# Eight row buffers instead of four in an expert loop, and one set of eight semaphores for two layers

## The chip, the cores and the metric

The kernel runs on one core of a Trainium2 chip. The metric is the device time of one execution in microseconds (us). Before the change it is 607.91 us, the median of three runs (606.37 to 610.05).

The core has five engines that run their own instruction streams and meet at semaphores: TensorE (PE; its weight loads are listed apart as PEld), VectorE (DVE), ScalarE (ACT), GpSimd (POOL) and SyncE (SP), which here only issues DMAs. Row and result transfers go through DMA queues: those of SP appear as q1, those of POOL as q0.

## What is computed

Two transformer layers on 2048 tokens of width 256 (8 sequences of 256). Cut to what matters:

```python
x = x + L0_attn(layernorm(x), ...)
x = x + L0_ffn(layernorm(x), ...)
x = x + L1_attn(layernorm(x), ...)
x = x + L1_ffn(layernorm(x), ...)

def L1_ffn(hidden, ...):                       # 32 experts, 4 of them for each token
    scores = sqrt(softplus(flat @ router_w.T))
    _, idx = top_k(scores + expert_bias, 4)
    topv = scores at idx, divided by their sum
    for e in range(32):
        g = clip(flat @ gate_w[e].T, -7, 7); u = clip(flat @ up_w[e].T, -7, 7)
        out += probs[:, e] * ((silu(g) * u) @ down_w[e].T)
    return out + the same with one shared expert for every token
```

## The kernel before

The front computes layer 0's projections, then come layer 0's attention, a middle stretch (output projection, layer 0's feed-forward, layer 1's projections), layer 1's attention with the router beside it, and from about 446 us the expert loop.

**Rows by expert.** POOL scatters each token's normalized row four times into a DRAM table ordered by expert (`rows_by_expert`). A row has 260 numbers: 256 of the token and 4 tags that say which pick of which token it is. The table is worked on in blocks of 128 rows of one expert; the inputs need 79 blocks, and the loops run over 80, in ten passes of eight (`TURNS`). The first eight blocks (`FIRST`) are written out, the others run in loops over the passes, each engine with its own loop.

**One block b** goes through these steps:
- SP loads its rows, 130 KB, into row buffer b mod 4 (`load_block`, L758 to L761). From block 4 on it first waits until the tags of block b - 4 have been read (`dest_read` at least b - 3, L760).
- PE waits for the load (`xb_loaded`, L1718) and transposes the rows with two matmuls (L1720). ACT copies the result to SBUF (L1230).
- PE multiplies with the gate and up weights (four matmuls, L1731); DVE clips (L2285) and multiplies (L2290), and then reads the tags from the row buffer (`read_tags`, L2304), which is the last use of that buffer. ACT makes the tanh (L1235), DVE the hidden values (L2298).
- PE transposes the hidden values (L1738), ACT copies them (L1247), PE multiplies with the down weights (L1742), and ACT copies the result to one of four result buffers (L1241).
- DVE works out from the tags where each row goes (L2309, L2316), and POOL stores the 128 results with an indirect DMA (L982) into `results_by_rank`. The fourth next block waits for that store twice: DVE before L2316 and ACT before L1241 (`y_stored`).

**The order on PE** is written out by hand. In step s it does: transposes of block s (L1720), gate and up of block s - 1 (L1731), down of block s - 3 (L1742), hidden transposes of block s - 2 (L1738). So a late load of block s holds back three other blocks that are under way. At the head of each pass PE reads the expert numbers of the pass into registers (L1724). DVE reads the tags of block s - 1 in its step s.

**Behind the loop** SP loads the results back by rank (`load_results`, L614): four ranks of 2 MB. The loads of rank 3 wait until the blocks of experts 0 to 28 are stored (74 blocks with these inputs), those of the next ranks for 75 and 76 blocks, and rank 0 for all. PE and DVE then weigh and add them (L1794, L2374), and SP writes the output (L794, L796).

**The parts.** In both layers the projected queries and keys are cut into three bfloat16 parts, kept in eight slots and stored to DRAM by SP (`save_front`, `save_middle`). Layer 0 has 16 such stores, two a slot, layer 1 has 12. Semaphore `saved[n][slot]` of layer n counts the stores of a slot by 16, and `wait_saved` waits for them before a slot is written again or the parts are loaded in their stacked form.

Of the kernel before, what the change touches and what calls it, by code (L numbers as in the profile page):

```python
# [16 lines left out]
P = 128  # L17
SEQS, SEQ, D = 8, 256, 256
# [21 lines left out]
EXPERTS, INNER, TOPK = 32, 128, 4  # L40
XW = D + TOPK
TAG = 16384.0
MASKED = -1.0e30
BLOCKS = -(-(TOKENS * TOPK + EXPERTS * (P - 1)) // P)
TURNS = 8
BLOCKS += -BLOCKS % TURNS
FEWEST = TOKENS * TOPK // P // TURNS
LEADING = 2 * TILES // TURNS + 1
FIRST = 8
# [11 lines left out]
SLOTS, RESTS = 8, 4  # L61
# [14 lines left out]
SPLIT0 = [j for j in JOBS0 if j[1][0] in "QK"]  # L76
# [160 lines left out]
def two_block_kernel(nc, x_in, wqkv0, wproj, bproj, wffn, debias, wdown, center, slope,  # L237
                     wqkv1, bq1, bk1, bv1, router, ebias, wexp_in, out):
    ctx = ExitStack()
    with ctx:  # L240
# [18 lines left out]
        V1_AT = CTX_AT + TILES * XW  # L259
        arena = sb("arena", [P, END_AT])  # L260
# [11 lines left out]
        parts0 = part_slots((RING_AT_F, LAND + TILES * D))  # L272
# [34 lines left out]
        ident = sb("ident", [P, P])  # L307
# [24 lines left out]
        parts = part_slots((PARTS_AT + HALF_PARTS + RESTS_SIZE, PARTS_AT))  # L332
# [15 lines left out]
        pvs_all = sb("pvs", [P, 4 * XW])  # L348
# [37 lines left out]
        tagb, pad, valid = (cut(exps, 4 * CHUNK + i * BLOCKS, BLOCKS) for i in range(3))  # L386
        experts = cut(arena, ONE_AT, EXPERTS * EW)
        mT = [cut(pvs_all, i * CHUNK, CHUNK)[0:MW, :] for i in range(2)]
        xb = cut(pvs_all, 0, 4 * XW, "p (b d) -> p b d", b=4)
        wr = sb("wr", [P, KD, EXPERTS])  # L390
        ebb = sb("ebb", [P, EXPERTS])
        iota32 = sb("iota32", [P, EXPERTS])
# [2 lines left out]
        tag4 = sb("tag4", [P, 4, TOPK])  # L395
# [31 lines left out]
        bank = [cut(banks, 512 * i, 512) for i in range(8)]  # L427
# [31 lines left out]
        hi_ready = [sem(f"hi_ready{n}") for n in range(2)]  # L459
        mid_ready = [sem(f"mid_ready{n}") for n in range(2)]  # L460
        low_ready = [sem(f"low_ready{n}") for n in range(2)]
        saved = [[sem(f"saved{n}_{i}") for i in range(SLOTS)] for n in range(2)]
        stacked = [[sem(f"stacked{n}_{c}") for c in range(CHUNKS)] for n in range(2)]
        unit_ready = [sem(f"unit_ready{n}") for n in range(2)]
        unit_done = [sem(f"unit_done{n}") for n in range(2)]
# [37 lines left out]
        dest_read = sem("dest_read")  # L503
# [12 lines left out]
        shid_ready = sem("shid_ready")  # L516
        sdown_ready = sem("sdown_ready")
        sdown_added = sem("sdown_added")
        xb_loaded = [sem(f"xb_loaded{i}") for i in range(4)]
        xb_turned = sem("xb_turned")  # L520
        xbT_copied = sem("xbT_copied")
        gu_ready = sem("gu_ready")
# [21 lines left out]
        def xs_rows(first):  # L544

            return xs[bass.ds(first, P), :]

        def block_trips(eng):

            eng.wait_ge(blocks_ready, 2)  # L550
            return eng.value_load(trips_i[0:1, 1:2], min_val=0, max_val=BLOCKS // TURNS - FEWEST) + FEWEST

# [41 lines left out]
        def wait_saved(eng, n, jobs):  # L594

            for j in jobs:
                eng.wait_ge(saved[n][j % SLOTS], (j // SLOTS + 1) * 16)

        def wait_maxima(eng, n, b):
            if n == 0:  # L600
# [33 lines left out]
        def _(sp):  # L634
# [23 lines left out]
            def save_front(c):  # L658
                for j in range(4 * c, 4 * c + 4):
                    sp.wait_ge(low_ready[0], j + 1)  # L660
                    sp.dma_start(scratch[0][c, :, j % 4 * P:(j % 4 + 1) * P, :].rearrange("a r t -> r a t"),
                                 parts0[j % SLOTS]).then_inc(saved[0][j % SLOTS], 16)

            def stack_front(c):
                wait_saved(sp, 0, range(4 * c, 4 * c + 4))
# [21 lines left out]
            def save_middle(c):  # L687
                for j in range(3 * c, 3 * c + 3):
                    kind = SPLIT1[j][1]
                    row = (0, P, D)[("Q0", "Q1", "K0").index(kind)]  # L690
                    rows = GROUPS * HD if kind == "K0" else P
                    sp.wait_ge(low_ready[1], j + 1)
                    sp.dma_start(scratch[1][c, :, row:row + rows, :].rearrange("a r t -> r a t"),
                                 parts[j % SLOTS][0:rows]).then_inc(saved[1][j % SLOTS], 16)

            def stack_middle(c):
                wait_saved(sp, 1, range(3 * c, 3 * c + 3))
# [59 lines left out]

            def load_block(start, b, q, again):  # L758
                if again:
                    sp.wait_ge(dest_read, b - 3)  # L760
                sp.dma_start(xb[:, q, :], xs_rows(start)).then_inc(xb_loaded[q], 16)  # L761

            sp.wait_ge(blocks_ready, 1)
            needs = [sp.alloc_register(f"need{i}") for i in range(4)]
            for group in range(FIRST // 4):
                first = first_of(group)
                for need, value in zip(needs, first[4:]):
                    sp.reg_alu(need, value, 3, ALU.bitwise_and)
                for j in range(4):
                    sp.wait_ge(picks_placed, needs[j])  # L770
                    load_block(first[j], 4 * group + j, j, group > 0)
            sp.wait_ge(picks_placed, 3)
            trips = block_trips(sp)
            with sp.Fori(FIRST // TURNS, trips) as i:
                starts = starts_of(TURNS * i, TURNS)
                for j in range(TURNS):
                    load_block(starts[j], TURNS * i + j, j % 4, True)
            sp.wait_ge(blocks_ready, 3)
            for n, k in enumerate(range(TOPK - 1, 0, -1)):
                at = (TOPK - 1 + n) * 4  # L780
                stored = [sp.value_load(stored_i[0:1, at + q:at + q + 1], min_val=(n + 1) * TOKENS // P * 4,
                                        max_val=BLOCKS * 4) for q in range(4)]
# [505 lines left out]
        def _(pe):  # L1288
# [427 lines left out]
            def turn_block(i, q):  # L1716
                p = q % 2
                pe.wait_ge(xb_loaded[q], i * 16 + 16)  # L1718
                for k in range(KD):
                    ins = pe.transpose(bank[p][:, k * P:(k + 1) * P], xb[:, q, k * P:(k + 1) * P], ident[:, :])  # L1720
                ins.then_inc(xb_turned, 1)

            def experts_of(first, size=8):
# [27 lines left out]
            def start_step(s, i, e, n, q, first=8):  # L1751
                turn_block(i, q)
                if first >= 1:
                    gate_up(s - 1, e[n - 1], 1 - q % 2)

            def blocks_of_pass(i, more):

                e = experts_of(TURNS * i - 4, TURNS + 4)
                by_4 = i * (TURNS // 4)
                finish_step(TURNS * i, e, 4, 0)  # L1760
                for j in range(1, TURNS):
                    start_step(TURNS * i + j, by_4 + j // 4, e, 4 + j, j % 4)
                    finish_step(TURNS * i + j, e, 4 + j, j % 2)
                if more:
                    start_step(TURNS * i + TURNS, by_4 + TURNS // 4, e, TURNS + 4, 0)

            e = experts_of(0)
            for s in range(8):
                start_step(s, s // 4, e, s, s % 4, s)
                finish_step(s, e, s, s % 2, s)  # L1770
            start_step(8, 2, e, 8, 0)
            trips = block_trips(pe)
            with pe.Fori(FIRST // TURNS, trips - 1) as i:
                blocks_of_pass(i, True)
# [1 line left out]
            end = trips * TURNS  # L1776
            e = experts_of(end - 8)
# [12 lines left out]
            for k in range(TOPK - 1, -1, -1):  # L1790
                for i, t in enumerate(PE_TILES):
# [3 lines left out]
                              start=False, stop=(k == 0), skip_group_check=True).then_inc(y_multiplied, 1)  # L1795
# [3 lines left out]
        def _(dve):  # L1799
# [208 lines left out]
            rows, upto, over, these = (cnt[i] for i in range(4))  # L2008
# [239 lines left out]
            for k in range(KD):  # L2248
# [4 lines left out]
                ins = dve.tensor_tensor(prod[:, k, NSEL * SELW + NSEL:FW].rearrange("p (n s) -> p n s", s=LORA),  # L2253
                                        upd_w[:, k], wdb[:, k].unsqueeze(2).broadcast_to([P, NSEL, LORA]), ALU.mult)
# [46 lines left out]
            def read_tags(b, q):  # L2301

                dve.wait_ge(xb_turned, b + 1)
                dve.tensor_tensor(tag4[:, q, :], xb[:, q, D:XW], tagb[:, bass.ds(b, 1)].broadcast_to([P, TOPK]),  # L2304
                                  ALU.subtract).then_inc(dest_read, 1)

            def find_nearest(b, q):
# [8 lines left out]
                dve.scalar_tensor_tensor(out=goes[:, q:q + 1], in0=near[:, q:q + 1], scalar=float(TOKENS * TOPK - 1),  # L2316
                                         in1=pad[:, bass.ds(b, 1)], op0=ALU.min, op1=ALU.max).then_inc(dest_ready, 1)

            def dve_step_moe(s, p, q, first=8, stored=None):
                clip(s - 1, 1 - p)  # L2320
                product(s - 1, 1 - p)
                read_tags(s - 1, (q - 1) % 4)
                if first >= 3:
                    find_nearest(s - 3, (q + 1) % 4)
                hidden(s - 1, 1 - p, first >= 3)
                if first >= 3:
                    find_rows(s - 3, (q + 1) % 4, stored)
# [11 lines left out]
            dve.wait_ge(experts_loaded, 16 * 9)  # L2339
            dve.wait_ge(shid_ready, TOKENS // CHUNK)  # L2340
            for b in range(1, TURNS * LEADING):
                dve_step_moe(b, b % 2, b % 4, b, stored=(b - 3) // 4 * 16 if b >= 7 else None)
                t, second = divmod(b - 1, 2)
                if t < TILES and second:
                    score_sum(t)
                elif t < TILES:
                    score_product(t)
# [6 lines left out]
            trips = block_trips(dve)  # L2354
            with dve.Fori(LEADING, trips) as i:
                for j in range(TURNS):
                    dve_step_moe(TURNS * i + j, j % 2, j % 4, stored=(i * (TURNS // 4) + (j - 3) // 4) * 16)
            end = trips * TURNS
            ended_4 = trips * (TURNS // 4)
            dve_step_moe(end, 0, 0, stored=(ended_4 - 1) * 16)  # L2360
            for j in range(2, 4):
                find_nearest(end - 4 + j, j)
                find_rows(end - 4 + j, j, (ended_4 - 1) * 16)
# [70 lines left out]
```

## Time and profile before

| | before |
|---|---|
| median of three runs | 607.91 us |
| lowest and highest | 606.37, 610.05 us |
| span of the profiled execution | 624.5 us |
| PE busy in the span | 550.5 us (88%) |
| DVE, ACT, POOL busy | 433.0, 346.5, 241.2 us |
| mean rate of DMA | 153 GB/s |

The profiled execution is one of its own: its span is 16.6 us longer than the median of the runs without a profile. All rows below are of that execution. Times in them count from the start of the span. A busy PE is a PE with a matmul under way; the matmuls overlap, so the distance between starts tells more than the busy time. The expert loop lies between 446 and 596 us, and its blocks can be told apart by the pairs of transposes on L1720.

### The profile page before, as it was taken

How to read it: one execution, taken by the hardware profiler on the slowest of the kernel's cores; microseconds unless marked ns; L12 is line 12 of the kernel's file. 1: busy time of each engine (PE TensorE's matmuls, PEld its weight loads, DVE VectorE, ACT ScalarE, POOL GpSimd, SP SyncE). 2: the span in 40 equal slices, each digit the busy share in tenths (PEclk: the TensorE clock that was granted, in tenths of full speed). 3: DMA queues.
4: the chain of work that ended last, by engine and by line, in shares of the span. 5: the costliest groups of instructions: out<-in, count | busy, mean ns of one | idle time of the engine just before them, and what ended most of it. 6: DMA issues, size and time to landing. Idle time of an engine off the chain costs nothing.

```text
span 624.5 us, 14114 instructions
## 1 busy us (share of the span) xinstructions
PE 550.5 (88%) x4231; PEld 390.9 (63%) x4232; DVE 433.0 (69%) x1298; ACT 346.5 (55%) x898; POOL 241.2 (39%) x341
## 2 busy tenths in 40 slices
PE   9998799999879989989998888866589999989996
PEld 4665455665458754666666665534367787778775
DVE  5678858888147886677788683535667777778755
ACT  3533657776826578456675456513146565656672
POOL 2533000000153213266544435556735555555530
PEclk9999979999999999999999899778799999999998
DMA  8599707000680005766505162235545454445498
GB/s 252 179 304 331 211 1 207 3 3 3 192 219 1 2 1 166 209 206 183 229 19 206 62 229 71 70 137 219 170 126 140 140 159 144 151 135 154 143 396 328
DMA packets 49554, 95.24 MB, mean 153 GB/s; under 512 B 8596, under 2 KB 40540, under 8 KB 46940
## 3 DMA queue, kind: packets, MB, share of 16 engines
q1 hardware_dynamic: 41820, 75.34, 39.4%
q0 software_dynamic: 7680, 19.21, 8.2%
q8 instruction: 30, 0.49, 0.3%
q14 instruction: 24, 0.20, 0.1%
HBM read 58.54 MB, written 35.59 MB: 151 GB/s over the span
## 4 chain that ended last, share of the span: by engine, by line
PE 54%; DVE 20%; issue 9%; ACT 6%; DMA 4%; POOL 3%; another core or an unknown queue 2%; SPq 1%; DVEq 0%; ACTq 0%; POOLq 0%
PE banks L1731 7%; PE banks L1513 6%; PE banks L1469 5%; PE banks L1322 4%; PE banks L1742 4%; PE banks L1534 4%; DVE mx L2087 3%; DVE mx L2090 3%; PE banks L1399 3%; PE banks L1794 2%; PE banks L1328 2%; DMA arena<-negT 2%; PE banks L1720 2%; DMA pvs<-rows_by_expert 2%
## 5 line engine op out<-in xcount | busy, mean ns | idle before, releaser
L1162 ACT ACTIVATE arena<-banks 128x512 f32<-128x512 f32 (+1 forms) x256 | 130.1, 550 | 83.3 <-PE banks L1513 45.8
L982 POOL DMA_INDIRECT results_by_rank<-attn_w,goes x80 | 77.3, 966 | 72.2 <-issue 47.9
L1513 PE MATMUL banks<-arena 98*128 98x256 bf16 (+1 forms) x512 | 88.6, 267 | 15.9 <-DVE arena L2186 3.8
L2087 DVE TENSOR_REDUCE mx<-banks 128x4 f32<-128x1024 f32 x64 | 76.0, 1220 | 18.1 <-PE banks L1469 18.0
L922 POOL DMA_INDIRECT rows_by_expert<-arena,bpb x64 | 63.2, 987 | 57.6 <-ACT arena L1162 22.4
L1469 PE MATMUL banks<-arena 96*128 96x256 bf16 (+1 forms) x512 | 81.5, 263 | 4.2 <-DVE mx L2087 2.5
L1731 PE MATMUL banks<-arena,attn_w 128*128 x320 | 84.4, 387 | 0.3 <-issue 0.3
L1513 PEld LDWEIGHTS banks<-arena 98*128 98x128 bf16 x512 | 43.2, 100 | 49.7 <-ACT arena L1162 15.0
L2090 DVE TENSOR_REDUCE mx<-banks 128x4 f32<-128x1024 f32 (+1 forms) x48 | 57.7, 1221 | 22.3 <-PE banks L1473 20.2
L1469 PEld LDWEIGHTS banks<-arena 96*128 96x128 bf16 x512 | 49.9, 99 | 20.0 <-issue 6.0
L1731 PEld LDWEIGHTS banks<-arena,attn_w 128*128 128x128 f32 x320 | 55.6, 194 | 5.1 <-issue 0.7
L1742 PE MATMUL banks<-arena,attn_w 128*128 x160 | 49.0, 388 | 7.4 <-issue 4.1
L1235 ACT ACTIVATE attn_w<-attn_w 128x128 f32<-128x128 f32 x80 | 24.8, 310 | 53.3 <-DVE attn_w L2285 40.0
L2285 DVE TENSOR_SCALAR attn_w<-banks 128x256 f32<-128x256 f32 x80 | 34.0, 424 | 24.8 <-PE banks L1731 12.3
L848 POOL DMA_DIRECT2D arena<-negT x24 | 12.1, 509 | 99.5 <-ACT negT L1084 99.5
L1473 PE MATMUL banks<-mask_s,identb 128*128 128x128 bf16 x256 | 40.3, 221 | 0.5 <-issue 0.5
L1742 PEld LDWEIGHTS banks<-arena,attn_w 128*128 128x128 f32 x160 | 28.8, 189 | 16.5 <-issue 12.8
L1720 PE MATMUL banks<-ident,pvs 128*128 128x128 f32 x160 | 31.7, 281 | 7.7 <-DMA pvs<-rows_by_expert 7.7
L1534 PE MATMUL banks<-arena 128*17 128x256 f32 x512 | 34.7, 389 | 1.1 <-ACT pvs L1093 1.1
L944 POOL TENSOR_SCALAR_AFFINE_SELECT arena<-arena 128x256 f32<-128x256 f32 x64 | 26.0, 418 | 21.2 <-ACT arena L1162 21.1
L1241 ACT ACTIVATE attn_w<-banks 128x256 f32<-128x256 f32 x80 | 31.0, 387 | 2.8 <-DMA results_by_rank<-attn_w,goes 2.5
L840 POOL TENSOR_TENSOR arena<-arena 128x512 bf16<-128x512 f32 x16 | 18.2, 1160 | 37.1 <-ACT arena L994 37.1
(253 smaller groups left out, 1095.7 us busy)
## 6 DMA issues: line engine op xcount, KB each, us to landing
arena<-parts_dram SPq DMA_DIRECT2D x72, 256.0 KB, 4.1
pvs<-rows_by_expert SPq DMA_DIRECT2D x80, 130.0 KB
parts_dram<-arena SPq DMA_DIRECT2D x24, 384.0 KB, 4.8
arena<-results_by_rank SPq DMA_DIRECT2D x6, 1024.0 KB, 10.3
arena<-in SPq DMA_DIRECT2D x2, 2304.0 KB
rows_by_expert<-zero SPq DMA_DIRECT2D x1, 4160.0 KB, 23.6
arena<-in SPq DMA_DIRECT2D x2, 1920.0 KB
arena<-in SPq DMA_DIRECT2D x3, 768.0 KB
```

The lines of the kernel that those rows point to most:

```text
L922: pool.indirect_dma_start(xs, bass.IndirectOffsetOnAxis(ap=slot[:, t, k:k + 1], axis=0), xn4[:, t, :], None).then_inc(placed[max(k - 1, 0) ...
L982: pool.indirect_dma_start(ys, bass.IndirectOffsetOnAxis(ap=goes[:, j % 4:j % 4 + 1], axis=0), yb[j % 4], None).then_inc(y_stored[j % 4], 16)
L1162: act.activation(p_ring[n][:, i % P_RING, :], st_bank[RING_AT[n]["s", b, s] % 3][:, 0:P_WIDTH[n]], ACT.Exp, scale=HD ** -0.5).then_inc(exp ...
L1469: ins = pe.matmul(dst[:, a * nk:(a + 1) * nk], q_rows(n, slice(0, STACK), h0 + a, b, qt * P, P), k_rows(n, slice(0, STACK), h0 + a, b, 0, ...
L1473: ins = pe.matmul(dst[:, a * nk + nk - P:(a + 1) * nk], identb[:, :], mask_s[:, :], start=False, stop=True)
L1513: ins = pe.matmul(dst[:, at:at + SEQ - q0], keys, q_rows(n, slice(0, ROWS), s, b, q0, SEQ - q0), start=True, stop=(n == 0 or b < POOL_MASKS))
L1534: ins = pe.matmul(pv_bank[rows, col:col + SEQ], vals, p[:, kt * SEQ:(kt + 1) * SEQ], start=(kt == 0), stop=(kt == QT - 1))
L1720: ins = pe.transpose(bank[p][:, k * P:(k + 1) * P], xb[:, q, k * P:(k + 1) * P], ident[:, :])
L1731: ins = pe.matmul(bank[2 + p][:, 0:2 * INNER], xbT[:, p, k, :], experts[:, bass.ds(e * EW + k * 2 * INNER, 2 * INNER)], start=(k == 0), st ...
L1742: pe.matmul(bank[6 + p][:, 0:D], hidT[:, p, :], experts[:, bass.ds(e * EW + 2 * KD * INNER, D)], start=True, stop=True).then_inc(y_ready, 1)
L2087: ins = dve.tensor_reduce(out, src.rearrange("p (q h k) -> p q h k", q=QT, k=nk), AX.X, ALU.max)
L2090: ins = dve.tensor_reduce(out, src.rearrange("p (h k) -> p h k", k=nk), AX.X, ALU.max)
```

## The change

The row buffers become eight. Four lie where they were, four in the part of `arena` that held layer 1's values (`V1_AT`). Each has its own load semaphore. SP's wait before a load asks for the tags of block b - 8 instead of b - 4, and the first eight loads ask for none. PE's wait counts passes instead of half passes. The tags, their distances and the destinations stay in four slots. The 16 `saved` semaphores become eight: the counts of layer 1 go on where those of layer 0 end (two stores a slot).

```diff
+RING = 8
-        xb = cut(pvs_all, 0, 4 * XW, "p (b d) -> p b d", b=4)
+        xb = [cut(pvs_all, i * XW, XW) for i in range(4)] + [cut(arena, V1_AT + i * XW, XW) for i in range(RING - 4)]
-        saved = [[sem(f"saved{n}_{i}") for i in range(SLOTS)] for n in range(2)]
+        saved = [sem(f"saved{i}") for i in range(SLOTS)]
-        xb_loaded = [sem(f"xb_loaded{i}") for i in range(4)]
+        xb_loaded = [sem(f"xb_loaded{i}") for i in range(RING)]
-                eng.wait_ge(saved[n][j % SLOTS], (j // SLOTS + 1) * 16)
+                eng.wait_ge(saved[j % SLOTS], (n * (len(SPLIT0) // SLOTS) + j // SLOTS + 1) * 16)
                 if again:
-                    sp.wait_ge(dest_read, b - 3)
-                sp.dma_start(xb[:, q, :], xs_rows(start)).then_inc(xb_loaded[q], 16)
+                    sp.wait_ge(dest_read, b - (RING - 1))
+                sp.dma_start(xb[q], xs_rows(start)).then_inc(xb_loaded[q], 16)
-                    load_block(first[j], 4 * group + j, j, group > 0)
+                    load_block(first[j], 4 * group + j, 4 * group + j, False)
-                    load_block(starts[j], TURNS * i + j, j % 4, True)
+                    load_block(starts[j], TURNS * i + j, j, True)
                 pe.wait_ge(xb_loaded[q], i * 16 + 16)
                 for k in range(KD):
-                    ins = pe.transpose(bank[p][:, k * P:(k + 1) * P], xb[:, q, k * P:(k + 1) * P], ident[:, :])
+                    ins = pe.transpose(bank[p][:, k * P:(k + 1) * P], xb[q][:, k * P:(k + 1) * P], ident[:, :])
-                    start_step(TURNS * i + j, by_4 + j // 4, e, 4 + j, j % 4)
+                    start_step(TURNS * i + j, i, e, 4 + j, j)
-                dve.tensor_tensor(tag4[:, q, :], xb[:, q, D:XW], tagb[:, bass.ds(b, 1)].broadcast_to([P, TOPK]),
+                dve.tensor_tensor(tag4[:, q % 4, :], xb[q][:, D:XW], tagb[:, bass.ds(b, 1)].broadcast_to([P, TOPK]),
-                read_tags(s - 1, (q - 1) % 4)
+                read_tags(s - 1, (r - 1) % RING)
```

The rest of the diff passes the new buffer number through the written-out steps and the two loops of DVE.

## Rows read from the trace of the kernel before

**Rows 1.** Windows: loop, entry, end. Busy us (count) by engine, PEclk, DMA share, GB/s.
```profile
463.90:591.40 127.50, 119.64 (x640) 99.46 (x640) 96.81 (x456) 75.27 (x284) 68.44 (x71) 1.00 0.51 148
446.00:463.90 17.90, 13.91 (x60) 10.73 (x60) 11.47 (x44) 6.81 (x24) 8.49 (x9) 0.78 0.46 133
591.40:624.50 33.10, 26.27 (x119) 21.19 (x117) 18.90 (x56) 15.47 (x49) 5.96 (x6) 0.95 0.89 345
```

**Rows 2.** Waits of SP, 440 to 596 us: total us, times, longest.
```profile
SPq L761 <- DVE tag L2304: 60.1, 56, 2.6
```

**Rows 3.** Waits of all engines, 463 to 591.4 us, the same columns.
```profile
POOL results_by_rank L982 <- DVE goes L2316: 6.7, 4, 2.1
...
PEld banks L1720 <- DMA pvs<-rows_by_expert: 2.7, 4, 1.0
...
PE banks L1720 <- DMA pvs<-rows_by_expert: 1.4, 3, 0.7
```

**Rows 4.** Timeline (start, us, engine, what, idle before), PE, 482.8 to 492.1 us.
```profile
484.52 0.38 PE L1720 MATMUL banks<-ident,pvs 128*128 128x128 f32 x2
...
486.14 0.38 PE L1720 MATMUL banks<-ident,pvs 128*128 128x128 f32 x2
...
488.61 0.44 PE L1720 MATMUL banks<-ident,pvs 128*128 128x128 f32 x2 [0.68 <-DMA pvs<-rows_by_expert]
...
490.32 0.38 PE L1720 MATMUL banks<-ident,pvs 128*128 128x128 f32 x2
```

**Rows 5.** Timeline, 484.8 to 485.6 us: a tag read and the next load.
```profile
484.85 0.21 DVE L2304 TENSOR_TENSOR tag<-pvs,arena 128x4 f32<-128x4 f32 x1
...
485.23 0.33 SPq L761 DMA_DIRECT2D pvs<-rows_by_expert  x1
```

**Rows 6.** Timeline, PE, 529 to 535 us.
```profile
530.61 0.38 PE L1720 MATMUL banks<-ident,pvs 128*128 128x128 f32 x2
...
533.02 0.44 PE L1720 MATMUL banks<-ident,pvs 128*128 128x128 f32 x2 [0.54 <-DMA pvs<-rows_by_expert]
...
534.73 0.38 PE L1720 MATMUL banks<-ident,pvs 128*128 128x128 f32 x2
```

**Rows 7.** Timeline, PE, 582.5 to 587 us.
```profile
582.87 0.38 PE L1720 MATMUL banks<-ident,pvs 128*128 128x128 f32 x2
...
584.81 0.44 PE L1720 MATMUL banks<-ident,pvs 128*128 128x128 f32 x2 [0.15 <-DMA pvs<-rows_by_expert]
...
586.53 0.38 PE L1720 MATMUL banks<-ident,pvs 128*128 128x128 f32 x2
```

**Rows 8.** Timeline, 461.9 to 464.3 us: blocks 7 and 8, loop entry.
```profile
462.17 0.38 PE L1720 MATMUL banks<-ident,pvs 128*128 128x128 f32 x2
462.17 1.04 SPq L761 DMA_DIRECT2D pvs<-rows_by_expert  x2
...
463.94 0.20 PEld L1720 LDWEIGHTS banks<-ident,pvs 128*128 128x128 f32 x2 [0.34 <-DMA pvs<-rows_by_expert]
463.95 0.44 PE L1720 MATMUL banks<-ident,pvs 128*128 128x128 f32 x2
```

**Rows 9.** DMA by queue (packets, MB, share) at 485.2:488.7; below it 581.8:585.3.
```profile
q1 hardware_dynamic: 320, 0.29, 34.8%
q0 software_dynamic: 118, 0.34, 24.2%
q14 instruction: 1, 0.01, 0.5%
...
q8 instruction: 1, 0.02, 2.6%
```

**Rows 10.** Timeline, 548 to 555.6 us: a wait of PE.
```profile
555.00 0.69 PE L1742 MATMUL banks<-arena,attn_w 128*128 x2 [1.40 <-ACT attn_w L1247]
```

**Rows 11.** Timeline, 590.2 to 593 us: a store, and the first load of rank 3.
```profile
590.28 0.95 POOL L982 DMA_INDIRECT results_by_rank<-attn_w,goes  x1 [0.62 <-issue]
...
592.74 0.34 SPq L614 DMA_DIRECT2D arena<-results_by_rank  x1
```

More of the change, by code:

```diff
@@ L661, in save_front @@
                     sp.dma_start(scratch[0][c, :, j % 4 * P:(j % 4 + 1) * P, :].rearrange("a r t -> r a t"),
-                                 parts0[j % SLOTS]).then_inc(saved[0][j % SLOTS], 16)
+                                 parts0[j % SLOTS]).then_inc(saved[j % SLOTS], 16)
             def stack_front(c):
@@ L693, in save_middle @@
                     sp.dma_start(scratch[1][c, :, row:row + rows, :].rearrange("a r t -> r a t"),
-                                 parts[j % SLOTS][0:rows]).then_inc(saved[1][j % SLOTS], 16)
+                                 parts[j % SLOTS][0:rows]).then_inc(saved[j % SLOTS], 16)
             def stack_middle(c):
@@ L1758, in blocks_of_pass @@
                 e = experts_of(TURNS * i - 4, TURNS + 4)
-                by_4 = i * (TURNS // 4)
                 finish_step(TURNS * i, e, 4, 0)
                 for j in range(1, TURNS):
-                    start_step(TURNS * i + j, by_4 + j // 4, e, 4 + j, j % 4)
+                    start_step(TURNS * i + j, i, e, 4 + j, j)
                     finish_step(TURNS * i + j, e, 4 + j, j % 2)
                 if more:
-                    start_step(TURNS * i + TURNS, by_4 + TURNS // 4, e, TURNS + 4, 0)
+                    start_step(TURNS * i + TURNS, i + 1, e, TURNS + 4, 0)
             e = experts_of(0)
             for s in range(8):
-                start_step(s, s // 4, e, s, s % 4, s)
+                start_step(s, 0, e, s, s, s)
                 finish_step(s, e, s, s % 2, s)
-            start_step(8, 2, e, 8, 0)
+            start_step(8, 1, e, 8, 0)
             trips = block_trips(pe)
@@ L2317, in find_rows, with dve_step_moe @@
                                          in1=pad[:, bass.ds(b, 1)], op0=ALU.min, op1=ALU.max).then_inc(dest_ready, 1)
-            def dve_step_moe(s, p, q, first=8, stored=None):
+            def dve_step_moe(s, p, q, r, first=8, stored=None):
                 clip(s - 1, 1 - p)
                 product(s - 1, 1 - p)
-                read_tags(s - 1, (q - 1) % 4)
+                read_tags(s - 1, (r - 1) % RING)
                 if first >= 3:
@@ L2341, in _ @@
             for b in range(1, TURNS * LEADING):
-                dve_step_moe(b, b % 2, b % 4, b, stored=(b - 3) // 4 * 16 if b >= 7 else None)
+                dve_step_moe(b, b % 2, b % 4, b % RING, b, stored=(b - 3) // 4 * 16 if b >= 7 else None)
                 t, second = divmod(b - 1, 2)
@@ L2356, in _ @@
                 for j in range(TURNS):
-                    dve_step_moe(TURNS * i + j, j % 2, j % 4, stored=(i * (TURNS // 4) + (j - 3) // 4) * 16)
+                    dve_step_moe(TURNS * i + j, j % 2, j % 4, j, stored=(i * (TURNS // 4) + (j - 3) // 4) * 16)
             end = trips * TURNS
             ended_4 = trips * (TURNS // 4)
-            dve_step_moe(end, 0, 0, stored=(ended_4 - 1) * 16)
+            dve_step_moe(end, 0, 0, 0, stored=(ended_4 - 1) * 16)
             for j in range(2, 4):
```

## Prediction, made before the changed kernel was built or run

> **What bounds the kernel now.** I read the windows first, then the waits, then the timeline of PE. The windows cut the end of the kernel into the entry of the expert loop, the loop and what follows [rows 1]. In the loop PE is busy for 119.6 of 127.5 us at full clock, while DVE has 96.8, ACT 75.3, and the DMA engines are half used. PE is the bound there. The timeline shows its pace: pairs of transposes start at 484.52 and 486.14 us, so a block takes 1.62 us when nothing is late [rows 4]. The loop as a whole is slower: its 640 matmuls are 71 blocks of nine, so a block takes 127.5 / 71 = 1.80 us [rows 1]. The difference, 71 x 0.18 = 13 us, is what PE loses to all causes together.
>
> The change touches the loads, so the question is how much of the time PE loses to them. SP waits for a tag read before 56 of its loads, 60.1 us in all [rows 2]. That looks large, but SP has nothing else to do, and its wait costs nothing unless PE then waits for the load. The waits of the engines show that between 463 and 591.4 us this happened four times: 2.7 us of idle weight loading and 1.4 us of idle matmuls in front of the transposes [rows 3]. The same stalls stand in both rows, so they are not to be added.
>
> Why are the loads just in time? The tags are read at 484.85 us, the row buffer is free at 485.06, and the load starts at 485.23 [rows 5]. It is for the transposes that were due at 486.14 + 1.62 = 487.76 us. They came at 488.61 [rows 4]. So a load has 2.5 us, this one took up to 3.4 and most take less than 2.5. That is the margin which the change makes larger.
>
> **Part 1: the load runs seven blocks ahead.** The load of block b no longer waits for the tags of block b - 4 but for those of b - 8. Its lead grows by four steps, from 2.5 to 2.5 + 4 x 1.62 = 9.0 us. The slowest load that PE waited for took 3.4 us, so each of the four stalls should go. I price a stall by the pairs of transposes around it, since the pair after it comes late as well:
> - 486.14 to 490.32 us is 4.18 us for two steps of 1.62, so 0.94 us lost [rows 4]
> - 530.61 to 534.73: 4.12 less 3.24 is 0.88 us [rows 6]
> - 582.87 to 586.53: 3.66 less 3.24 is 0.42 us [rows 7]
> - 462.17 to 463.95: 1.78 less 1.62 is 0.16 us; here the load came late because SP was entering its loop [rows 8]
>
> The sum is 2.40 us. The two idle sums of 1.4 and 2.7 us [rows 3] bound it from both sides, and I take 2.4, which counts the late pair and not the idle engine.
>
> What makes such a load slow? In the stretches of the first and the third of them one packet of an instruction queue moved beside the rows [rows 9]. I take that as the likely cause. It would stay after the change, but be hidden by the longer lead.
>
> What is late next: nothing that the profile shows for the four places. The other idle time of PE in the loop, at the heads of the passes and behind results that could not be stored yet, has nothing to do with row buffers and stays.
>
> **Part 2: the first eight loads wait for no tags.** Loads 4 to 7 go out as soon as SP can issue them, and SP, no longer held at loads 5 to 7, enters its loop earlier (this is what removes the 0.16 us above). PE takes blocks 5 to 7 at its own pace already, so no more is won. Several loads now follow each other closely beside the first stores. I take nothing for that; the bounds are 0 and +1.7 us for each store that would come late. The nearest row is a place in the loop where PE waited 1.40 us behind a result that had no free buffer [rows 10], in a step that lost about 1.7 us.
>
> **Part 3: what SP does earlier at the end.** SP reaches its waits for stored blocks about 6.5 us earlier. The loads of rank 3 wait for block 73, though. Its store was issued by POOL at 590.28 us, and the load starts at 592.74 [rows 11], right behind its landing: SP was not late there by more than about 0.2 us. So the early arrival brings 0 to 0.2 us, and I take 0. What follows (33.1 us, DMA engines 89% busy [rows 1]) moves as a whole with the end of the loop.
>
> **Part 4: the rest.** PE and DVE read four of the eight row buffers from another tensor, in instructions of the same shape; they read and write that tensor in the same loop now. The new buffers lie where layer 1's values were, which PE last reads before the blocks are counted, and SP's first load waits for that count anyway. The tags stay in four slots, as now. PE waits as often as before, for one value in a pass instead of two. The merged semaphores count 32 in layer 0 and go on with 48 and 64 in layer 1; layer 0's counts are full before layer 1's attention work starts, so each wait ends at the same store as before. I take nothing for all these; the work of PE hides DVE's and SP's register steps, and their cost would show only if SP took more than a step for a load (it waits 60.1 us in 56 loads, about 1.1 us of each 1.62).
>
> **The sum.** 624.5 - 2.4 = 622.1 us for the profiled execution, or 0.38% less. The runs without a profile are 16.6 us faster than this span, and I don't know where. In the same proportion 607.9 us become 605.6 us. About 0.5% (3 us) is what a measurement of this kernel can tell from no change, so the forecast itself is still "the same". Its own range is 604.6 to 606.7, by 1.2 and 3.3 us less.
>
> **Rivals.**
> 1. *Late loads are more frequent without a profile than with it.* The three runs differ by 3.7 us, and a lead of 2.5 us against a load that takes nearly that is the one place in the loop which I know to be so tight. With twice as many late loads the gain is 4.8 us: 603.1 us. Against it: the profiled run is the slower one, and it has only four.
> 2. *The stalls are absorbed.* A stall of PE gives the stores time. POOL waited 6.7 us in four places for destinations, which wait for older stores [rows 3]. If PE runs on without stalls, it may meet those waits instead. Half of the gain or more is then given back: 606.7 to 607.9 us, say 607.4. That also is the time if the profile itself made the four loads late, and the change does not do what it says.
> 3. *Slower: the burst at the entry of the loop holds back the stores.* From block 4 to 14 the loads are limited only by SP, two in about 1 us [rows 8] instead of one in 1.62, while the first four results leave. A result buffer is needed again after four steps, 6.5 us. If the landing of a store is pushed behind that point, ACT and DVE stand, and PE with them. With all four buffers late, each at 1.7 us, it costs 6.8 us: 605.6 + 6.8 = 612.4. Against it: DMA was 46% used at the entry [rows 1], and seven loads of 130 KB are few for engines that move 345 GB/s in the last stretch.
>
> On that rival the Trainium skill has a rule, in "DMA: Bandwidth & Descriptors", section "Queues, rings and completion order": each DMA engine takes turns between the queues that have work for it, a packet at a time. The rows agree as far as they go: row loads (q1) and stores (q0) both moved in the same 3.5 us [rows 9]. By that rule a store loses about a turn for each of its own packets, however many loads are queued, no buffer is late, and the time is the forecast's 605.6 us.
>
> **Chances.** Forecast 0.43, rival 1 0.22, rival 2 0.25, rival 3 0.10. Faster by over 0.5% (below 604.9 us) is rival 1 and the lower edge of the forecast: 0.26. Slower by over 0.5% (above 610.9 us) is rival 3: 0.10. Within 0.5%: 0.64. The range has to hold 8 in 10: from 602.5, just below rival 1, to 609.5, above rival 2 with the 1.7 us of one late store added. It leaves out rival 3 and little else.
>
> **What the profile after would show.** Right: no wait of PE's transposes for a load between block 5 and the end of the loop, pairs 1.62 us apart where slow loads fall, SP still waiting for tags about as long, transposes 9 us behind their load instead of 2.5, and the distance from the first pair to the last shorter by 2 to 2.5 us. The stretch behind the loop stays at about 33 us. Wrong: waits for loads remain (then the queue and not the buffer is the limit), the waits for stores on ACT and DVE grow by what those for loads lose (rival 2), or stores land late in the first steps of the loop (rival 3). A gain much above 3 us would mean late loads that this profile doesn't have.

## The result, and the profile after the change

The changed kernel takes 602.68 us, the median of 22 runs (599.23 to 607.90). The kernel before, run beside it, takes 606.18 us (600.67 to 610.14, 22 runs). The ratio of the runs is 0.9958, with a 95% interval of 0.9939 to 0.9977. (It isn't the ratio of the two medians, which stand 3.5 us or 0.58% apart.) So by the ratio the change saves 0.42%, or 2.5 us, with 1.4 and 3.7 us as the ends of the interval. That is a gain, but one below the 0.5% that the prediction named.

The page of the profile gives the span and the busy times of the engines:

```profile
span 599.9 us, 14110 instructions
PE 544.4 (91%) x4231; PEld 389.7 (65%) x4232; DVE 433.3 (72%) x1298; ACT 345.8 (58%) x898; POOL 241.2 (40%) x341
```

Three windows of the kernel after: from the pair of block 8 to the last pair, from the first pair to that of block 8, and from the last pair to the end. The columns are those of [rows 1].

```profile
444.30:566.95 122.65, 118.23 (x642) 99.69 (x641) 97.02 (x457) 75.04 (x284) 68.75 (x72) 1.00 0.50 153
429.55:444.30 14.75, 13.94 (x60) 11.21 (x61) 10.89 (x43) 6.61 (x24) 8.66 (x9) 0.77 0.52 159
566.95:599.90 32.95, 26.46 (x119) 21.18 (x117) 18.88 (x56) 15.47 (x49) 5.95 (x6) 1.00 0.91 347
```

Set against [rows 1], the loop seems 4.8 us shorter and the span 24.6 us. Most of that is not the change. A second profile of the kernel before (run e10_before_again, same code) shows these windows:

```profile
446.33:571.43 125.10, 118.96 (x640) 99.75 (x640) 96.95 (x456) 75.33 (x284) 69.19 (x72) 1.00 0.51 151
431.43:446.33 14.90, 13.78 (x61) 10.21 (x61) 10.89 (x43) 6.82 (x24) 8.36 (x9) 0.83 0.50 141
571.43:604.60 33.17, 26.39 (x119) 21.21 (x117) 18.89 (x56) 15.47 (x49) 5.98 (x6) 0.99 0.90 345
```

Its span is 604.6 us, not 624.5. Its first pair starts at 431.43 us, 15.9 us earlier than in the execution on which the prediction rests. That execution was unlike the others before the expert loop began, and in the loop too. So from here on the kernel before is judged by several profiles.

The waits in the loop after the change (SP's first, then the others; us in total, times, longest). They answer [rows 2, 3] ("issue" as the releaser means that the profile shows nothing that the engine waited for):

```profile
SPq L762 <- DVE tag L2304: 68.3, 65, 2.6
...
POOL results_by_rank L983 <- DVE goes L2316: 11.9, 12, 2.1
...
PE banks L1743 <- issue: 2.9, 8, 0.6
...
PE banks L1743 <- ACT attn_w L1248: 1.6, 2, 1.0
```

SP still waits for tag reads, as predicted. No row of PE or PEld names a load any more. The timeline shows why: a load on SP, and three pairs of transposes on PE (start, us). The load at 484.74 us is that of block 37, whose pair starts at 494.31:

```profile
484.74 0.33 SPq L762 DMA_DIRECT2D arena<-rows_by_expert  x1
...
492.68 0.38 PE L1721 MATMUL banks<-ident,arena 128*128 128x128 f32 x2
...
494.31 0.38 PE L1721 MATMUL banks<-ident,arena 128*128 128x128 f32 x2
...
495.93 0.38 PE L1721 MATMUL banks<-ident,arena 128*128 128x128 f32 x2
```

The lead is 9.57 us where it was 2.5 [rows 5], and the pairs come 1.62 us apart. From the first pair to the last it takes 137.1 to 137.4 us in three profiles after the change, and 140.0 in e10_before_again: 2.7 us less, where 2 to 2.5 were predicted.

### The profile page after: what moved, and what is told of

Read it like the earlier page. It is cut to its first block, busy times and chain, and to the rows that moved or that the text cites. A ratio compares the mean times of both kernels' runs of the same rounds, so it can differ in the third digit from the quotient of the medians.

```text
span 599.9 us, 14110 instructions
## 1 busy us (share of the span) xinstructions
PE 544.4 (91%) x4231; PEld 389.7 (65%) x4232; DVE 433.3 (72%) x1298; ACT 345.8 (58%) x898; POOL 241.2 (40%) x341
## 4 chain that ended last, share of the span: by engine, by line
PE 57%; DVE 22%; DMA 6%; ACT 6%; issue 4%; POOL 4%; SPq 1%; DVEq 0%; ACTq 0%; POOLq 0%
PE banks L1732 11%; PE banks L1514 6%; PE banks L1743 6%; PE banks L1470 5%; PE banks L1323 4%; PE banks L1535 4%; DVE mx L2090 4%; DVE mx L2087 3%; PE banks L1721 3%; PE banks L1329 2%; DMA arena<-results_by_rank 2%; DMA arena<-negT 2%; DVE st L1869 1%; PE banks L1739 1%; PE banks L1294 1%
## 5 line engine op out<-in xcount | busy, mean ns | idle before, releaser
L1242 ACT ACTIVATE attn_w<-banks 128x256 f32<-128x256 f32 x80 | 31.0, 388 | 3.2 <-DMA results_by_rank<-attn_w,goes 2.9
L1231 ACT ACTIVATE attn_w<-banks 128x256 f32<-128x256 f32 x80 | 30.0, 376 | 0.0
```

## The experiments

**The theory** is that of the prediction: the lead of the loads makes the gain. Its rivals: the merged semaphores make it, or the entry of the loop, or it is not the lead but luck in which loads are slow. A second pair of profiles of both kernels (e0_after_again, e10_before_again) and a third of the kernel after (e11_after_third) show what varies by itself.

> The changed kernel once more, beside the others on the same chip, with a second profile. Theory: ratio to the kernel before 0.994 to 0.998, no waits for loads after block 8, first to last pair of transposes as short as in the first profile (122.6 us from block 8 to block 79). The 17.8 us by which the stretch before the loop was shorter in its first profile should not show in the times; if it belongs to the profiled execution of before, the first block is turned near 430 us here as well as in the two runs with the old lead.

Measured: 602.1 us, ratio 0.9928 [0.9896, 0.996], 122.78 us from block 8 to block 79; the first pair starts at 431.93 us.

> The kernel before once more, for a second profile. Theory (the first profile of it was an unusual execution, in the stretch before the loop and at the loop's entry, where SP took 0.7 us for single instructions): the first pair of transposes comes near 430 us and not at 447.4; first pair to block 8 in 15.4 to 15.7 us, block 8 to 79 in 124.2 to 124.5 and not 127.5; ratio 1.

Measured: 606.47 us, ratio 0.9997 [0.9966, 1.0029]. The first pair is early, as expected (431.43 us), but 14.90 us to block 8 and 125.11 us from there both lie outside what was expected.

> The changed kernel for a third time, on the chip of the run with the cut read, as its comparison. Theory: ratio to the kernel before 0.993 to 0.998; first pair to block 8 in 14.3 to 14.8 us, block 8 to 79 in 122.2 to 122.8.

Measured: 603.29 us, ratio 0.9964 [0.9933, 0.9995]; 14.25 us to block 8 and 123.04 us from there, both just outside what was expected. The ratio of the changed kernel thus came out at 0.9958, 0.9928 and 0.9964 in three sets of runs, and the kernel before gave 0.9997 against itself.

**Eight buffers with the old wait.**

```diff
-                    sp.wait_ge(dest_read, b - (RING - 1))
+                    sp.wait_ge(dest_read, b - 3)
-                    load_block(first[j], 4 * group + j, 4 * group + j, False)
+                    load_block(first[j], 4 * group + j, 4 * group + j, group > 0)
```

> The changed kernel with its eight buffers and merged semaphores, but each load (from block 4 on) waits for the tags of block b - 4 as in the kernel before, so the lead is 2.5 us again. Theory (the gain is the longer lead): all of the gain goes, time within 0.2% of the kernel before, and PE's transposes wait again for loads at two to five places after block 8. Rival A (the gain is where the buffers lie, the separate semaphores, or the merged counts): time stays 0.4% below the kernel before, as with the change.

Measured: 604.48 us, ratio 0.9979 [0.9952, 1.0007]. This interval holds the kernel before (1) and the change (0.996), so alone it decides nothing. On the same chip, though, the changed kernel took 602.10 us (e0, 600.70 to 604.67 in 11 runs) and this one 603.52 to 606.18 in 12: 2.2 us more by the means, 1.4 to 3.1 as its 95% interval. So the gain goes with the lead. The late loads are back too. The waits of PE from 444 to 570 us (one of the three is at block 7, the other two lie behind block 8):

```profile
PE banks L1721 <- DMA arena<-rows_by_expert: 1.2, 3, 0.7
```

And PE's timeline around the largest:

```profile
510.93 0.38 PE L1721 MATMUL banks<-ident,arena 128*128 128x128 f32 x2
...
513.44 0.44 PE L1721 MATMUL banks<-ident,arena 128*128 128x128 f32 x2 [0.68 <-DMA arena<-rows_by_expert]
...
515.15 0.38 PE L1721 MATMUL banks<-ident,arena 128*128 128x128 f32 x2
```

From 510.93 to 515.15 is 4.22 us for two steps of 1.62: 0.98 us lost, as at the first place of before (0.94). The loop from block 8 to the last block takes 124.24 us, against 122.64 in the profile after.

**The merged semaphores alone**, in the kernel before:

```diff
-        saved = [[sem(f"saved{n}_{i}") for i in range(SLOTS)] for n in range(2)]
+        saved = [sem(f"saved{i}") for i in range(SLOTS)]
-                eng.wait_ge(saved[n][j % SLOTS], (j // SLOTS + 1) * 16)
+                eng.wait_ge(saved[j % SLOTS], (n * (len(SPLIT0) // SLOTS) + j // SLOTS + 1) * 16)
```

> The kernel before with the merged semaphores for stored parts alone; four row buffers. Theory: the merge costs and brings nothing, ratio 0.998 to 1.002. Rival A in its form with the merged counts: ratio about 0.996, and the stretch before the expert loop becomes shorter, as in the one profile of the changed kernel, where the first block was turned at 429.6 us and not at 447.4.

Measured: 605.43 us, ratio 0.9986 [0.9951, 1.002], loop 124.43 us. The merge brings nothing that can be measured; beside e0 on the same chip this run is 3.5 us slower by the means (2.0 to 5.0). What the merge does is make room for four more load semaphores: 16 + 4 semaphores become 8 + 8. The eight buffers without the merge were not tried.

**One step of lead more than before** (`b - 4` in the wait, first loads without a wait up to block 4), **and one less** (`b - 2`, up to block 2).

> The changed kernel, but each load waits for the tags of block b - 5: the lead is 2.5 + 1.62 = 4.2 us. The slowest load seen before took 3.4 us. Theory: one step more is enough, ratio to the kernel before 0.994 to 0.998 as with the change, no wait of the transposes for loads after block 8. Rival B (the gain needs the run-ahead of seven, for instance for the entry of the loop or for bursts of slow loads): ratio nearer to 1 than the change's, waits for loads remain.

Measured: 602.09 us, ratio 0.9939 [0.9904, 0.9974], loop 122.19 us. One step, a lead of about 4.2 us, gives the whole gain of the loop. The other three steps add nothing that this run shows.

> The changed kernel, but each load waits for the tags of block b - 3: the lead shrinks from 2.5 to 0.9 us. Theory (a load needs about 2.3 us until its transposes can start, and what is missing is lost by PE): the transposes of block b come about 2.4 us after the tags of block b - 3, which come 2.3 us after the transposes of block b - 2. So two steps take 4.7 us and not 3.25, 0.7 us more a step, some 50 us in 72 steps: about 655 us, and PE waits for loads in nearly every step. If PE waited for something else in those steps, the time would stay within 10 us of the kernel before.

Measured: 656.52 us, ratio 1.0834 [1.0778, 1.0889]. With a lead of 2.5 - 1.62 = 0.9 us most loads are late. Its waits of PE for the two halves of the buffers, 444 to 622 us:

```profile
PE banks L1721 <- DMA arena<-rows_by_expert: 21.5, 26, 2.1
...
PE banks L1721 <- DMA pvs<-rows_by_expert: 11.0, 17, 1.3
```

Three pairs in a row on PE's timeline of e3:

```profile
500.18 0.44 PE L1721 MATMUL banks<-ident,arena 128*128 128x128 f32 x2
...
503.07 0.44 PE L1721 MATMUL banks<-ident,arena 128*128 128x128 f32 x2 [1.01 <-DMA arena<-rows_by_expert]
...
504.79 0.44 PE L1721 MATMUL banks<-ident,arena 128*128 128x128 f32 x2
```

The loop grows to 169.49 us, 0.64 us a block more than with `b - 3`. So the kernel before stood just at the edge: a step less costs 45 us in the loop, a step more saves 2.

**The long lead in the loop, the old wait at its entry** (the first eight loads):

```diff
-                    sp.wait_ge(dest_read, b - (RING - 1))
+                    sp.wait_ge(dest_read, b - (3 if isinstance(b, int) else RING - 1))
-                    load_block(first[j], 4 * group + j, 4 * group + j, False)
+                    load_block(first[j], 4 * group + j, 4 * group + j, group > 0)
```

> The changed kernel, but the first eight loads wait as before (from block 4 on for the tags of block b - 4); only the loads in the loop run seven ahead. The profiles so far show 14.3 and 14.8 us from the first pair of transposes to that of block 8 with the change, and 15.4 to 15.7 with the old waits there. Theory (the entry is a part of the gain of its own, about 1.1 us, beside pass heads and late loads): first pair to block 8 in 15.4 to 15.7 us, block 8 to block 79 in 122.2 to 122.8, and the ratio to the kernel before at 0.995 to 0.998. Rival (the entry is shaped by the scatter and not by the waits): 14.3 to 14.8 us, ratio as with the change.

Measured: 604.52 us, ratio 0.9973 [0.995, 0.9996]. From the first pair to that of block 8 it takes 15.42 us, and two pairs there wait for loads:

```profile
439.05 0.44 PE L1721 MATMUL banks<-ident,arena 128*128 128x128 f32 x2 [0.27 <-DMA arena<-rows_by_expert]
...
446.44 0.44 PE L1721 MATMUL banks<-ident,pvs 128*128 128x128 f32 x2 [0.45 <-DMA pvs<-rows_by_expert]
```

From block 8 to block 79 it takes 123.28 us, a little more than the 122.2 to 122.8 expected and than the three profiles of the changed kernel (122.64 to 123.04).

**Loads slowed by other traffic.** The same copy of 512 KB goes out on SP's queue ahead of one load in each pass, once in the kernel before (e7) and once in the changed one (e8). It is added work, and nothing reads what it writes.

```diff
+        extra = nc.dram_tensor("extra", [BLOCKS // TURNS, TOKENS // 4, D], F32, kind="Internal").ap()
...
+                    if j == 3:
+                        sp.dma_start(extra[bass.ds(i, 1), :, :].rearrange("o t d -> (o t) d"),
+                                     x_in[0:TOKENS // 4, :]).then_inc(first_loaded, 16)
```

> The kernel before with one copy of 512 KB from DRAM to DRAM in each pass of the loop, queued by SP ahead of the load of the pass's fourth block; nothing needs it. At the 345 GB/s of the last stretch it takes 1.5 us, beside other traffic up to 3. Theory (any delay of a load beyond a margin of about 0.2 us is lost by PE): 1.5 to 3 us lost in each of nine passes, 13 to 27 us, 619 to 633 us; the transposes wait for loads in the fourth step of each pass.

> The changed kernel with the same copy of 512 KB in each pass ahead of the load of its fourth block. Theory (a lead of 9.0 us takes in a delay of 3 us): no wait of the transposes for loads, 0 to 4 us more than the changed kernel, for stores that come late: 602 to 607 us. Rival (the loads behind the copy are late by their queue, however far ahead they are issued, or late stores take their place): 13 to 27 us more, as in the kernel before.

Measured: e7 612.82 us, ratio 1.014 [1.0089, 1.0191]; e8 603.04 us, ratio 0.9962 [0.9931, 0.9992]. In the kernel before the copy costs PE a wait in eight of the nine passes (in the first of them the load was early enough). The waits of PE in the loop of e7:

```profile
PE banks L1725 <- DMA pvs<-rows_by_expert: 7.0, 8, 1.2
```

PE's timeline around one of them:

```profile
490.90 0.38 PE L1725 MATMUL banks<-ident,pvs 128*128 128x128 f32 x2
...
493.83 0.44 PE L1725 MATMUL banks<-ident,pvs 128*128 128x128 f32 x2 [1.13 <-DMA pvs<-rows_by_expert]
...
495.54 0.38 PE L1725 MATMUL banks<-ident,pvs 128*128 128x128 f32 x2
```

Here 4.64 - 3.24 = 1.40 us are lost. The loop of e7 takes 132.56 us, about 8 us more than e4's. In the changed kernel the loads behind the copy take 3.0 to 4.1 us from issue to the last packet of their rows, where 1.7 to 2.2 is usual. But their lead there is 6 to 10 us; no row of PE names a load, and the loop takes 123.11 us. The loop of e8, in the columns of [rows 1]:

```profile
444.38:567.49 123.11, 118.22 (x641) 99.72 (x640) 97.04 (x457) 75.06 (x284) 69.11 (x72) 1.00 0.64 191
```

So the same disturbance costs 8 us with the short lead and at most about 0.5 with the long one. The size was overrated for e7 (13 to 27 us were expected): a stall there lost 0.9 to 1.5 us, and only the load right behind the copy came late.

**What is left at the heads of the passes.** After the change PE still stands at each head, where it reads 12 expert numbers into registers. This run reads them in three pieces of 4, 4 and 3, each shortly before its use:

```diff
-                e = experts_of(TURNS * i - 4, TURNS + 4)
+                e = [None, *experts_of(TURNS * i - 3, 4)]
...
+                    if j in (1, 5):
+                        e += experts_of(TURNS * i + j, 4 if j == 1 else 3)
```

> The changed kernel, with PE's read of the expert numbers for a pass (12 registers at the head, 0.85 to 0.95 us) cut into three reads of 4, 4 and 3 registers: at the head, behind gate and up of the pass's first block, and behind those of its fifth. Theory (what a pass head costs is that part of the read and the branch that PE's sequencer isn't ahead by; it is ahead when loads are early): the head loses 0.1 us instead of 0.54, the reads within the pass nothing, since four matmuls (0.87 us) are queued when they start; 8 x 0.4 = 3 to 4 us less from block 8 to 79 (119 instead of 122.6), ratio 0.987 to 0.992. Rival (the reads within the pass stop PE for their whole length): 0 to 3 us more than the changed kernel.

Measured: 610.43 us, ratio 1.0089 [1.0054, 1.0124]: slower by about 7 us than the changed kernel on the same chip (e11, 603.29), so the rival, with 0 to 3 us more, missed as well. The register reads of PE's sequencer (min/median/max in ns), first in the kernel after, then in e9:

```profile
L1725 PEldq TENSOR_LOAD <-eb_i x11: 592/912/1110, 426.1 to 568.2; - x11
```
```profile
L1725 PEldq TENSOR_LOAD <-eb_i x29: 597/1000/1243, 426.9 to 576.6; - x29
```

A read of 3 or 4 registers takes as long as one of 12. Three of them in a pass take three times as long in all. The heads did not get shorter (0.65 us or more each), most of the steps behind the two added reads lose 0.2 to 0.5 us, and the waits of PE before its down matmuls show it (us, times, longest; in e9, 444 to 571 us):

```profile
PE banks L1743 <- issue: 6.3, 20, 0.8
```

In the kernel after it was 2.9 us in 8 places. The loop takes 130.95 us, where e11 takes 123.04. The idea fell.

## Why the prediction was right, and where its steps were not

The gain (2.3 us, from the 607.91 shown to 605.6) and "the same" by 0.5% hold: the measured ratio gives 2.5 us. The time itself, 602.68, is 2.9 us below the forecast, at the lower edge of the range, because more runs put the kernel before at 606.18 and not 607.91, and because the medians differ by more than the ratio says. And the sum was right for partly wrong reasons. To see it I take every distance between pairs from block 8 to the last block, less 1.625 us, and group them by place (us a profile; a head is the step from a pass's first pair to its second):

| profile | heads of loop passes 2 to 5 | head 6, and steps behind heads | steps at late loads | other | entry to block 8 |
|---|---|---|---|---|---|
| e10_before_again | 3.25 | 1.29 | 1.48 | 3.72 | 14.90 |
| e4_saved_only | 3.16 | 1.25 | 1.16 | 3.51 | 15.60 |
| e1_lead4 | 3.29 | 1.23 | 1.62 | 2.76 | 15.69 |
| after | 2.14 | 1.71 | 0.22 | 3.20 | 14.75 |
| e0_after_again | 2.12 | 1.65 | 0.22 | 3.39 | 14.32 |
| e11_after_third | 2.11 | 1.86 | 0.22 | 3.48 | 14.25 |
| e2_lead5 | 2.16 | 1.71 | 0.22 | 2.73 | 15.38 |

The upper three have the old lead, the lower four a longer one (e2 at its entry hardly so). Means of upper and lower: heads 2 to 5 give 1.10 us, late loads 1.20, head 6 and the steps behind heads take 0.47 back, the rest gives 0.13. That is 1.96 us in the loop, and with 0.95 at the entry 2.9 us in all. The prediction had 2.24 and 0.16. So its 2.4 came near partly by luck: one term was about 1 us too large, one 0.8 too small, and two of 1.10 and -0.47 us were not in it.

**Late loads in the loop: right in kind, too large.** Predicted were 0.94 + 0.88 + 0.42 = 2.24 us [rows 4, 6, 7]; the three profiles with the old lead hold 1.2 to 1.6, and 1.20 goes on the mean. The term was read from one execution, whose stalls at [rows 4] and [rows 7] were larger than in the others; the one of [rows 6] stands in all of them, with 0.86 to 0.98 us lost.

**The entry: right in kind, too small.** The term was 0.16 us [rows 8]. Six profiles with the old or nearly the old waits there (the upper three, e2, e5, e7 with 15.43) take 15.41 us on the mean, four with the new ones (after, e0, e11, e8 with 14.50) 14.46: 0.95 us. (e9, whose entry is that of the changed kernel, takes 13.99.) In the profile on which the prediction rests, SP took 1.04 us for one load at the loop's entry [rows 8], and so hid what the wait for tags costs. In e4 it shows as two waits up to the pair of block 8:

```profile
442.88 0.44 PE L1720 MATMUL banks<-ident,pvs 128*128 128x128 f32 x2 [0.34 <-DMA pvs<-rows_by_expert]
...
446.62 0.44 PE L1720 MATMUL banks<-ident,pvs 128*128 128x128 f32 x2 [0.28 <-DMA pvs<-rows_by_expert]
```

"PE takes blocks 5 to 7 at its own pace already, so no more is won" was therefore the wrong sentence of part 2. The sums to block 8 scatter by 0.5 us and more between profiles of one kernel, but the scatter lies ahead of block 4. From the pair of block 4 to that of block 8 it takes 6.50 us, four steps of 1.625, in all five profiles with the new waits, and 7.01 to 7.72 in the six with the others, e5 among them: 0.95 us more on the mean again. In the profile of the prediction it was 6.71, so there was little to be seen. That e5 keeps the loss shows the wait as its cause.

**The heads of the passes: wrong.** The prediction said that this idle time "has nothing to do with row buffers and stays". It shrank by 1.10 us in four heads, in every profile with a longer lead (in e5 and e8 too, 2.17 and 2.37; e9 changed the heads themselves), and in none with the old (e7 3.15, the profile of the prediction 3.02). Heads 7 to 9 did not shrink: they lose 0.59 to 0.71 us each with either lead. A head in e1, old lead: the pairs of transposes and the down matmul between them on PE's timeline:

```profile
487.43 0.38 PE L1721 MATMUL banks<-ident,pvs 128*128 128x128 f32 x2
...
489.26 0.69 PE L1743 MATMUL banks<-arena,attn_w 128*128 x2 [0.58 <-issue]
...
489.90 0.38 PE L1721 MATMUL banks<-ident,pvs 128*128 128x128 f32 x2
```

The register read of that head (ns, and its start):

```profile
L1725 PEldq TENSOR_LOAD <-eb_i x1: 849/849/849, 488.1 to 488.1; - x1
```

The same head in the kernel after, and its register read:

```profile
485.65 0.38 PE L1721 MATMUL banks<-ident,pvs 128*128 128x128 f32 x2
...
487.17 0.69 PE L1743 MATMUL banks<-arena,attn_w 128*128 x2 [0.27 <-issue]
...
487.81 0.38 PE L1721 MATMUL banks<-ident,pvs 128*128 128x128 f32 x2
```
```profile
L1725 PEldq TENSOR_LOAD <-eb_i x1: 949/949/949, 485.9 to 485.9; - x1
```

In e1 the read starts 0.7 us behind the pair, after the change 0.3 us, and the next pair is 2.47 against 2.16 us away. The transposes themselves waited for nothing in either. PE's sequencer, which hands the work to the engine, runs ahead of it, through register work and the branch to the next pass: its register instruction for the gate and up of this step comes 0.58 us before the pair after the change, though only 0.20 us before it in e1. Two of its register instructions stand on either side of the transposes: the one for the load's wait (L1719) and the one for the wait of gate and up (L1730). First e1, then the kernel after, at the same head:

```profile
L1719 PEldq FUSED_REGOPS  x1: 51/51/51, 486.7 to 486.7; - x1
...
L1730 PEldq FUSED_REGOPS  x1: 42/42/42, 487.2 to 487.2; - x1
```
```profile
L1719 PEldq FUSED_REGOPS  x1: 51/51/51, 484.9 to 484.9; - x1
...
L1730 PEldq FUSED_REGOPS  x1: 42/42/42, 485.1 to 485.1; - x1
```

From the one to the other it takes 0.54 us in e1 and 0.16 after the change. In e1 the load of this pair is issued at 484.88 us; its rows have landed by 486.82, its semaphore gets the last of its 16 counts at 487.18, and L1730 follows 0.04 us later. So the sequencer stood at the load's semaphore, and came to the branch and the register read later, although the engine had work queued and lost nothing at that place. It lost at the next. At heads 2 to 5 the distance from L1719 to L1730 is 0.35 to 0.54 us in all five profiles with the old lead and 0.13 to 0.16 with a longer one. At heads 6 to 9 it is 0.13 to 0.17 with either, and there the longer lead saves nothing. That the lead sets the length of heads 2 to 5 is shown by the runs; the path through the sequencer is read from its instructions in the trace, and no run changed it by itself. Why the sequencer is later at heads 7 to 9 with either lead is open.

**What was late next.** The prediction named nothing; 0.47 us came back, about half of it at head 6 and half in the step of block 42, right behind head 5. In that step, after the change, a down matmul waits for ACT's copy of the hidden values:

```profile
503.15 0.69 PE L1743 MATMUL banks<-arena,attn_w 128*128 x2 [0.56 <-ACT attn_w L1248]
```

As in rival 2 a part of the gain is given back, but to a wait for ACT and not for a store. Rival 2 as such did not happen: POOL's waits for destinations in the loop are 11.4 to 11.9 us in three profiles after the change, and 11.5 to 13.0 in e4, e1 and e10.

**Why some loads are slow** stays likely and no more. In three profiles (before, e1, after) the slowest loads of the loop fall on a packet of an instruction queue: in the first two the four that take over 2.6 us from issue to the last count of their semaphore; after the change, behind the loads issued close together at the entry, those of blocks 39 and 50 (2.7 us). But not every such packet has a slow load beside it: five of the 17 in these loops have none. The rows of block 39's load have landed after 2.2 us. The queues between 487.9 and 490.2 us there, in the columns of [rows 9]:

```profile
q1 hardware_dynamic: 228, 0.20, 29.5%
q0 software_dynamic: 94, 0.26, 28.6%
q14 instruction: 1, 0.01, 1.9%
```

No run took such packets away.

**Part 3** was right: the stretch behind the last pair lasts 32.4 to 33.3 us in all profiles, with either lead. **Part 4** was right by e4 for the semaphores, and by e1 for the place of the new buffers: with both and the old wait, no measurable difference from the kernel before, and a clear one from the changed kernel on the same chip.

**The other rivals.** Rival 1 (more late loads without a profile) would have given 603.1 us of 607.9, a ratio of 0.992, which lies outside the interval of 0.9939 to 0.9977 (the wider ones of e0 and e2, with fewer runs, would allow it). Rival 3 (the burst holds back stores) did not happen as a whole, since the entry became shorter. In one of the three profiles after the change it shows once: in e0 DVE waits 1.72 us and ACT 0.90 us for a store to land, at 450.6 us, and the pair of block 11 comes 0.54 us late. The burst is also smaller than I thought: SP issues load 7 only at 439.08 us after the change, as it waits for the scatter of its rows, so blocks 7 and 8 have a lead of 3.6 and 3.2 us and not 9. e8 put 512 KB a pass beside loads and stores, and nothing that PE needed came late. That fits the rule of the Trainium skill ("DMA: Bandwidth & Descriptors", "Queues, rings and completion order") by which the queues take turns: the store queue lost nothing that PE saw in e8, at a DMA share of 0.64. The late store of e0 fits less well, and no run took it apart.

**The 16.6 us** between the span and the runs without a profile, which I could not place, belonged to that one execution: the second profile's span is 19.9 us shorter, and 15.9 of them lie ahead of the first pair (447.35 against 431.43 us).

## What to carry to other kernels

A load that is issued when a buffer comes free has a lead of so many steps; set it against the slowest load, not the median one. Here one step more was enough (2.5 us loses 2, 4.2 loses nothing, 9 gains no more in the loop but bears a load of 4.1 us). A just-in-time load can cost at a place where no wait for it shows, since the sequencer that waits for it reaches the next branch or register read later. And read the size of rare stalls from several executions: the kind was right from one, the sizes were not.

## What the runs showed of the hardware that I had not expected

- A read of expert numbers into PE's registers took 0.85 to 1.1 us for 12 and 0.77 to 1.24 us for 3 or 4, so fewer and larger reads were cheaper here (e9: 7 us slower with three in a pass).
- An engine's sequencer may be the late one while the engine itself is not: 0.3 us at each of heads 2 to 5 here.
- Two profiled executions of the same code differed by 20 us in their span (624.5 and 604.6 us), 15.9 us of it ahead of the stage in question; in the loop from block 8 they differed by 2.4 us (127.46 and 125.11 us).
